# Selections signalled share by share, with a wait inside each group of them, in a graph network layer

## The chip, the cores and the metric

The kernel runs on one core of a Trainium2 chip. The metric is the device time of one execution in microseconds (us). Below, TensorE is the matmul engine (PE in the profile; PEld is its loading of weights), VectorE is DVE, ScalarE is ACT, GpSimd is POOL, and SyncE (SP) issues DMAs.

## The reference

```python
src, dst = (edge_index[0], edge_index[1])
h = jax.nn.relu(edge_attr @ W1.T + b1)
w = h @ W2.T + b2
msg = w * x[src]
agg = jax.ops.segment_sum(msg, dst, num_segments=x.shape[0])
return jax.nn.relu(x @ Ws.T + bs + agg @ Wn.T + bn)
...
h = jnp.maximum(_layernorm(x, axis=-1), 0.0)
x = x + _L0_gnn_ref(h, edge_index, edge_attr_17, ...)
```

There are 3125 nodes with 96 features and 103125 edges with 17 attributes. The edges are sorted by their destination. Inside the layer `x` is the normalized `h`.

## The kernel before

**Tiles.** An edge tile has 128 edges, a block 4 tiles, a half 4 blocks, a unit 2 halves (k = 0 and 1). There are 202 blocks: 25 units and 2 blocks more. Every engine has a loop with a body written out by hand, in turns; a turn (u, s) handles block s of unit u, with k = s // 4 and q = s % 4 its place in the half. VectorE's, ScalarE's and SyncE's loops take two units in one pass, TensorE's one.

**An edge block.** TensorE computes layer 1 (line 618), ScalarE its relu (501), TensorE layer 2 (629), VectorE the message, which is the product with the source nodes' rows (854). TensorE then sums the messages by destination with a one-hot matrix (641), and VectorE adds the result into the aggregate (882).

**The source rows** come in two ways. Of a half's 16 tiles GpSimd gathers 13 from HBM with indirect DMAs (421), in some halves 12, of which one more tile is fetched row by row by SyncE's and ScalarE's queues (272) and copied over (337). The last three tiles of each half are selected by TensorE: VectorE writes a selection `pick` for each of 25 groups of nodes (836), a 125x384 matrix of zeros and ones from comparing `srcx` with the group's number, and TensorE multiplies it with the three bf16 parts of the node rows, `h_part`, and sums over the groups in PSUM (656). VectorE brings the sums to SBUF (862).

**Order of the selections.** In the four turns of a half VectorE makes the 25 selections of the next half, one share in each turn: 6, 6, 6 and 7. A share is made in two parts (`picks(..., 0)` and `picks(..., 1)`), with the load of a register (875) between them; the second part has three selections, the first has the rest. In the turn VectorE's order is message, evacuation, offsets `srcx` (823) and attribute residues (809, 815) where the turn has them, one-hot, part 0, register load, part 1, aggregate. TensorE has 75 selection matmuls in a half, spread over its four turns; those of the first turn use groups 0 to 17.

**Signals.** `pick_done` is raised once in a half, by the last selection (838). TensorE waits for it ahead of the first selection matmul of the half (650). The selections of a half are written to `pick[k]`, of which there are two; VectorE waits on `peg_done` before it writes one again (831), and on `pick_done` before it writes `srcx[k]` again (822).

**SyncE's queue** issues in program order: for each half the transpose of the attribute stack (346), which waits for `stack_done`, the attributes two halves on (305), the sources for the selections (314), row fetches, and the indices for the gathers (324), which wait for the gathers that used the buffer before (323).

Of the kernel before, what the change touches and what calls it, by code (L numbers as in the profile page):

```python
# [8 lines left out]
HALF = 4  # L9
# [20 lines left out]
NC = N // NP  # L30
# [25 lines left out]
def peg_before(u, k):  # L56

    return UPEG * u + (0 if k else -PEG[0])


def peg_slices(k):

    work = [(j, c) for j in range(PEG[k]) for c in range(NC)]
    return [work[q * len(work) // HALF:(q + 1) * len(work) // HALF] for q in range(HALF)]


def peg_slot(k, q, slot):

    part = peg_slices(k)[q]
    return part[slot * len(part) // SLOTS:(slot + 1) * len(part) // SLOTS]  # L70


def peg_ends(k, q):
# [4 lines left out]
def peg_bank(k, j):  # L78
    return (j + k * PEG[0]) % BANKS


def peg_reuse(k, j):

    order = [peg_bank(a, b) for a in range(2) for b in range(PEG[a])] * 2
    at = UPEG + j + k * PEG[0]
    return next(d for d in range(1, at) if order[at - d] == order[at])


def gnn_layer(nc, x, src, src_rows, row_src, dst, attr, attr_rows, w1, w1_part, b1, w2, ws, wn, out):
# [10 lines left out]
    with ExitStack() as ctx:  # L100
# [3 lines left out]
        def sem(name):  # L104
            return ctx.enter_context(nc.semaphore(name))

        def bank(name, dt=fp32):
# [96 lines left out]
        srcx_done, pick_done, ahi_done, ar_done, amid_done, stack_done = (  # L204
            sem(n) for n in ("srcx_done", "pick_done", "ahi_done", "ar_done", "amid_done", "stack_done"))
# [4 lines left out]
            sem(n) for n in ("l1_done", "relu_done", "l2_done", "msg_done"))  # L210
        hot_done, scat_done, agg_done = (sem(n) for n in ("hot_done", "scat_done", "agg_done"))

        peg_done, evac_done = sem("peg_done"), sem("evac_done")
        row_io, early_done, early_sum = (sem(n) for n in ("row_io", "early_done", "early_sum"))
        own_done, chunk_done, fin_ps, fin_done = (sem(n) for n in ("own_done", "chunk_done", "fin_ps", "fin_done"))
# [7 lines left out]
        def known(i):  # L223
            return isinstance(i, int)

        def wait_count(eng, s, count):

            if not (known(count) and count < 1):
                eng.wait_ge(s, count)
# [47 lines left out]

        NODE_TASKS = -(-NC // 4)  # L280
        assert NODE_TASKS <= 2 * HALF

# [183 lines left out]
        def _(act):  # L466
# [25 lines left out]
            def attr_mid(u, k):  # L492
                act.wait_ge(ar_done, 2 * u + k + 1)
                a.copy(stack[k][:, :, 3 * ED:6 * ED].rearrange("p t (n f) -> p t n f", n=3),  # L494
                       nat_r[:, :, :].unsqueeze(2).broadcast_to([P, HTILES, 3, ED])).then_inc(amid_done, 1)
# [17 lines left out]
            def node_evacuate(i):  # L513
                act.wait_ge(node_ps, i + 1)
                n = min(4, NC - 4 * i)
                a.copy(hT_v[:, 4 * i:4 * i + n, :],
                       ps_g[i % 2][0:D, 0:n * NP].rearrange("p (c n) -> p c n", c=n)).then_inc(node_sb, 1)

            def turn(u, s, last=False, part=None):


                k, q = s // HALF, s % HALF
                early = known(u) and u == 0 and s < HALF
                if part is not None:
                    rows = row_numbers(mybir.EngineType.Activation, part)
                if early:
                    node_evacuate(2 * s)
                relu(u, s)
                if q == 2 and not last:
                    attr_hi(u + 1, k)  # L530
                if q == 3 and not last:
                    attr_mid(u + 1, k)
                if early and 2 * s + 1 < NODE_TASKS:
                    node_evacuate(2 * s + 1)
                if s == OWN_S and not (known(u) and u == 0):
                    own_copy(u - 1)
                if s == STORE_S and not (known(u) and u == 0):
                    store(u - 1)
                if part is not None:
                    row_gathers(act, part, rows)  # L540
# [4 lines left out]
            for s in range(UNIT):  # L545
# [7 lines left out]
                turn(0, s)  # L553
            act.wait_ge(node_sb, NODE_TASKS)
            act.wait_ge(own_rows, 1)
# [30 lines left out]
        def _(pe):  # L586
# [59 lines left out]
            def gather(u, s, slot):  # L646

                k, q = s // HALF, s % HALF
                if q == 0 and slot == 0:
                    pe.wait_ge(pick_done, 2 * u + k + 1)  # L650
                for j, c in peg_slot(k, q, slot):
                    ps = ps_g[peg_bank(k, j)]
                    if c == 0:
                        wait_count(pe, evac_done, peg_before(u, k) + j - peg_reuse(k, j) + 1)
                    at = PMAX - PEG[k] + j
                    last = mm(ps[:, 0:NPARTS * D], pick[k][:, c, at * TILE:(at + 1) * TILE],  # L656
                              h_part[:, c].rearrange("p n f -> p (n f)"), start=(c == 0), stop=(c == NC - 1))
                    if c == NC - 1:
                        last.then_inc(peg_done, 1)

            def turn(u, s, last=False):
# [9 lines left out]
                for j in range(BLOCK):  # L671
                    if not (known(u) and UNIT * u + s < 2):
                        scatter(*((u, s - 2) if s >= 2 else (u - 1, s + UNIT - 2)), j)
                    if not (early or last):
                        gather(u, s, BLOCK + j)
                if early and 2 * s + 1 < NODE_TASKS:
                    node_task(2 * s + 1)

            for s in range(UNIT):
# [3 lines left out]
                if s == HALF:  # L683
                    pe.wait_ge(h_parts, 1)
                    pe.wait_ge(node_sb, NODE_TASKS)
                    pe.wait_ge(outside_ready, 1)

                    for k in range(2):
                        last = mm(ps_count, outside[:, k:k + 1], ones[:, 0:1], start=(k == 0), stop=(k == 1))
# [45 lines left out]
        def _(dve):  # L735
# [15 lines left out]
            for q, (c0, c1) in enumerate(CHUNKS):  # L751
                dve.wait_ge(x_in[q], 32)
                for c in range(c0, c1):
                    last = v.bn_stats(stats[:, c, :], x_sb[:, c, :])
# [16 lines left out]
            for (c0, _), (dve_cols, _, _) in zip(CHUNKS, SHARES):  # L771
                c1 = c0 + dve_cols
                for c in range(c0, c1):
                    last = v.tensor_scalar(tmp_n[:, c, :], x_sb[:, c, :], stat[:, 1, c:c + 1], stat[:, 3, c:c + 1],
                                           ALU.subtract, ALU.mult)
# [42 lines left out]
            def src_offsets(u, k):  # L818

                h = 2 * u + k  # L820
                dve.wait_ge(srcb_in[k], 16 * (u + k))
                wait_count(dve, pick_done, h - 1)
                v.tensor_scalar(srcx[k][:, :], srcb[k][:, :], first[0:NP, 0:1], None,  # L823
                                ALU.subtract).then_inc(srcx_done, 1)
                dve.wait_ge(srcx_done, h + 1)

            def picks(u, k, q, part):

                h = 2 * u + k
                if q == 0 and part == 0:  # L830
                    wait_count(dve, peg_done, peg_before(u - 1, k) + PEG[k])
                cols = slice((PMAX - PEG[k]) * TILE, PICKS)
                c0, c1 = NC * q // HALF, NC * (q + 1) // HALF
                mid = c1 - PICKS_LATE
                for c in range(mid, c1) if part else range(c0, mid):
                    last = v.tensor_scalar(pick[k][:, c, cols], srcx[k][:, cols], float(c), None, ALU.is_equal)  # L836
                if q == HALF - 1 and part:
                    last.then_inc(pick_done, 1)

            def message(u, s, pos=None):  # L840
# [43 lines left out]
            def turn(u, s, last=False, pos=None):  # L884
# [18 lines left out]
                if q == 0 and more:  # L903
                    src_offsets(nu, nk)
# [174 lines left out]
```

## Time and profile before

| | |
|---|---|
| median of 3 runs | 867.91 us (867.21 to 868.91) |
| the profiled execution | 868.65 us, of which the span of the trace is 866.6 us |
| TensorE matmul / weight load busy | 789.0 / 712.5 us |
| VectorE busy | 574.0 us |
| GpSimd busy | 637.3 us |
| ScalarE busy | 230.0 us |
| granted TensorE clock | 0.995 of full speed |

Busy shares count an engine's instructions without what its sequencer does between them. The waits say what ended an engine's idle time; the timeline gives start and duration of single instructions or of rows of like ones.

### The profile page before, as it was taken

The page shows a single profiled execution, that of the slowest core. Times are in us where ns is not written, and L with a number is a line of the kernel's source. Part 1 is how long each engine was busy: PE and PEld are TensorE (multiplying, and loading weights), DVE is VectorE, ACT ScalarE, POOL GpSimd, SP SyncE. Part 2 cuts the span into 40 slices and gives each one's busy share as a digit, 9 for nine tenths or more (in the row PEclk, how much of TensorE's full clock was granted, in tenths as well). Part 3 has the DMA queues.
Part 4 walks back from the last instruction along what each step waited for, and adds up shares of the span by engine and source line. Part 5 has one row for each costly group of instructions (what it writes and reads, how often), then busy time and mean ns, then how long its engine had stood idle before and what let it go on. Part 6 is the DMA issues. An engine that isn't in the chain of part 4 may idle for free.

```text
span 866.6 us, 27963 instructions
## 1 busy us (share of the span) xinstructions
PE 789.0 (91%) x7240; PEld 712.5 (82%) x7240; DVE 574.0 (66%) x2283; ACT 230.0 (27%) x355; POOL 637.3 (74%) x663
## 2 busy tenths in 40 slices
PE   0679899999999999999999999999999999999996
PEld 0568788888888888888888888888888888888885
DVE  6666566666666666666666667666666666666664
ACT  2622222222222223222222223222222222222221
POOL 4777777777777777777777777777777777777770
PEclk9999999999999999999999999999999999999997
DMA  7633554464453453353353354353454354354350
GB/s 196 118 78 79 93 110 85 83 116 90 93 110 85 87 113 85 83 116 86 83 116 88 82 117 89 82 117 87 82 115 89 82 112 91 83 110 94 82 115 20
DMA packets 161441, 83.27 MB, mean 96 GB/s; under 512 B 137095, under 2 KB 150138, under 8 KB 161368
## 3 DMA queue, kind: packets, MB, share of 16 engines
q1 hardware_dynamic: 136392, 49.41, 25.3%
q0 software_dynamic: 20704, 31.84, 19.1%
q10 hardware_dynamic: 4272, 1.38, 0.7%
q14 instruction: 68, 0.56, 0.2%
q8 instruction: 5, 0.08, 0.0%
HBM read 52.84 MB, written 2.40 MB: 64 GB/s over the span
## 4 chain that ended last, share of the span: by engine, by line
PE 58%; issue 11%; DVE 10%; POOL 8%; SPq 7%; DMA 2%; DVEq 2%; ACT 0%; POOLq 0%
PE ps_g L656 35%; PE ps_l L629 12%; POOL gathered L421 8%; PE ps_ag L641 7%; DVE pick L836 6%; SPq L272 4%; PE ps_l L618 3%; SPq L346 2%; DVEq L875 1%; DVE gathered L862 1%; SPq L265 1%; DMA gathered<-h_rows,idx 1%; DMA x_sb<-x_in 1%; PE ps_l L610 1%; DVE nat_r L809 1%
## 5 line engine op out<-in xcount | busy, mean ns | idle before, releaser
L421 POOL DMA_INDIRECT gathered<-h_rows,idx x647 | 628.5, 971 | 202.7 <-issue 187.5
L656 PE MATMUL ps_g<-h_part,pick 125*128 125x288 bf16 x3675 | 674.5, 286 | 33.2 <-DVE pick L836 33.2
L656 PEld LDWEIGHTS ps_g<-h_part,pick 125*128 125x128 bf16 x3675 | 354.6, 115 | 55.5 <-issue 40.9
L629 PE MATMUL ps_l<-w_sb,relu 97*128 97x96 f32 x1616 | 291.6, 264 | 1.9 <-ACT relu L501 1.9
L629 PEld LDWEIGHTS ps_l<-w_sb,relu 97*128 97x128 f32 x1616 | 266.8, 193 | 23.7 <-DVE msg L854 1.8
L836 DVE TENSOR_SCALAR pick<-srcx 125x384 bf16<-125x384 f16 x1250 | 267.1, 279 | 13.0 <-issue 12.9
L641 PEld LDWEIGHTS ps_ag<-hot,msg 128*96 128x96 f32 x1616 | 230.0, 165 | 30.3 <-issue 5.7
L854 DVE TENSOR_TENSOR msg<-ps_l,gathered 128x384 f32<-128x384 f32 x202 | 112.3, 556 | 190.9 <-PE ps_l L629 173.1
L501 ACT ACTIVATE relu<-ps_l 96x512 f32<-96x512 f32 x202 | 119.8, 594 | 429.3 <-PE ps_l L618 337.5
L641 PE MATMUL ps_ag<-hot,msg 128*96 128x32 f32 x1616 | 225.5, 222 | 6.2 <-DVE aggT L882 5.6
L618 PE MATMUL ps_l<-stackT,w_s 122*96 122x512 bf16 x202 | 78.3, 388 | 5.3 <-DMA stackT<-stack 4.5
L862 DVE TENSOR_REDUCE gathered<-ps_g 128x96 f32<-128x288 f32 x147 | 65.8, 447 | 20.8 <-issue 20.8
L489 ACT CAST stack<-nat 128x816 bf16<-128x816 f32 x52 | 45.8, 880 | 98.2 <-DMA nat<-attr_half 98.2
L494 ACT CAST stack<-nat_r 128x816 bf16<-128x816 f32 x52 | 45.6, 877 | 79.4 <-DVE nat_r L809 79.4
L869 DVE TENSOR_TENSOR hot<-local,iota_f 128x128 f32<-128x128 f32 x202 | 57.9, 286 | 0.0
L934 DVE SCALAR_TENSOR_TENSOR fin_sb<-ps_l,x_sb 125x96 f32<-125x96 f32 x25 | 6.4, 258 | 48.6 <-PE ps_l L629 47.8
L882 DVE TENSOR_TENSOR aggT<-aggT,ps_ag 96x32 f32 x202 | 34.8, 172 | 2.2 <-PE ps_ag L641 1.7
L618 PEld LDWEIGHTS ps_l<-stackT,w_s 122*96 122x96 bf16 x202 | 25.0, 124 | 11.0 <-DMA stackT<-stack 4.9
L815 DVE TENSOR_TENSOR stack<-nat_r,stack 128x272 bf16<-128x272 f32 x51 | 22.8, 447 | 2.4 <-ACT stack L494 0.7
L809 DVE TENSOR_TENSOR nat_r<-nat,stack 128x272 f32<-128x272 f32 x52 | 22.8, 438 | 1.5 <-ACT stack L489 1.5
L823 DVE TENSOR_SCALAR srcx<-srcb,first 125x384 f16<-125x384 int32 x50 | 22.3, 447 | 0.0
L591 PE MATMUL ps_l<-dstf,ones 1*128 1x204 f32 x2 | 1.0, 604 | 17.1 <-DVE dstf L787 17.1
(71 smaller groups left out, 116.3 us busy)
## 6 DMA issues: line engine op xcount, KB each, us to landing
row_sb<-h_rows SPq DMA_DIRECT2D x960, 0.4 KB
gathered<-h_rows,idx POOLq DMA_INDIRECT x647
srcb<-src_rows SPq DMA_DIRECT2D x51, 187.5 KB
row_sb<-h_rows ACTq DMA_DIRECT2D x576, 0.4 KB
nat<-attr_half SPq DMA_DIRECT2D x52, 136.0 KB
out_rows<-fin_sb ACTq DMA_DIRECT2D x24, 46.9 KB
x_sb<-x_in SPq DMA_DIRECT2D x1, 1050.0 KB
idx<-src_half SPq DMA_DIRECT2D x52, 8.0 KB
```

The source lines that it names most:

```text
L421: pool.indirect_dma_start(g_sb[k][:, j, :], None, h_dram[:, :], bass.IndirectOffsetOnAxis(ap=idx_sb[k][:, j:j + 1], axis=0)).then_inc(gath ...
L489: a.copy(stack[k][:, :, 0:3 * ED].rearrange("p t (n f) -> p t n f", n=3), nat[k][:, :, :].unsqueeze(2).broadcast_to([P, HTILES, 3, ED])).t ...
L494: a.copy(stack[k][:, :, 3 * ED:6 * ED].rearrange("p t (n f) -> p t n f", n=3), nat_r[:, :, :].unsqueeze(2).broadcast_to([P, HTILES, 3, ED] ...
L501: a.activation(r_sb[s % 2][0:D, :], ps_l1[s % 2][0:D, :], ACT.Relu).then_inc(relu_done, 1)
L618: mm(ps_l1[s % 2][0:D, :], w1_s[:, :], stackT[k][0:KS, q * BLOCK:(q + 1) * BLOCK, :].rearrange("k t e -> k (t e)"), start=True, stop=True) ...
L629: last = mm(ps_l2[s % 2][:, j * D:(j + 1) * D], r_sb[s % 2][:, j * TILE:(j + 1) * TILE], w2_sb[:, :], start=True, stop=True)
L641: last = mm(ps_ag[0:D, 0:WIN], msg[s % 2][:, j, :], hot[s % 2][:, j, :], start=(j == 0), stop=(j == BLOCK - 1))
L656: last = mm(ps[:, 0:NPARTS * D], pick[k][:, c, at * TILE:(at + 1) * TILE], h_part[:, c].rearrange("p n f -> p (n f)"), start=(c == 0), sto ...
L836: last = v.tensor_scalar(pick[k][:, c, cols], srcx[k][:, cols], float(c), None, ALU.is_equal)
L854: v.tensor_tensor(msg[s % 2][:, :, :], ps_l2[s % 2][:, 0:BLOCK * D].rearrange("p (j f) -> p j f", j=BLOCK), g_sb[k][:, q * BLOCK:(q + 1) * ...
L862: v.tensor_reduce(g_sb[k][:, HTILES - PEG[k] + j, :], ps_g[peg_bank(k, j)][:, 0:NPARTS * D].rearrange("p (n f) -> p f n", n=NPARTS), AX.X, ...
L869: v.tensor_tensor(hot[s % 2][:, :, :], local[:, bass.ds(b * BLOCK, BLOCK)].unsqueeze(2).broadcast_to([P, BLOCK, WIN]), iota_f[:, 0:WIN].un ...
```

## The change

Two things are changed. `pick_done` is raised by the last selection of each of the four shares, and TensorE waits for three shares at the head of the half and for the fourth at the head of its second turn. And after the second selection of each part VectorE raises a new semaphore, `pick_pair`, and waits for it, if another selection follows in that part. As a part has three selections or four, that is two waits in each turn. The counts that VectorE waits for before it rewrites `srcx` follow the new numbering.

```diff
+def picks_before(h, q):
+
+    return HALF * (h - 1) + 1 + q
+
+
+def pairs_before(h, q):
+
+    return 2 * HALF * (h - 1) + 2 * q
...
+        pick_pair = sem("pick_pair")
...
+        assert max(c for k in range(2) for j, c in peg_slices(k)[0]) < NC * (HALF - 1) // HALF
...
                 if q == 0 and slot == 0:
-                    pe.wait_ge(pick_done, 2 * u + k + 1)
+                    pe.wait_ge(pick_done, picks_before(2 * u + k, HALF - 1))
+                if q == 1 and slot == 0:
+                    pe.wait_ge(pick_done, picks_before(2 * u + k, HALF))
...
-                wait_count(dve, pick_done, h - 1)
+                wait_count(dve, pick_done, picks_before(h - 1, 0))
...
-                for c in range(mid, c1) if part else range(c0, mid):
+                chunks = range(mid, c1) if part else range(c0, mid)
+                for c in chunks:
                     last = v.tensor_scalar(pick[k][:, c, cols], srcx[k][:, cols], float(c), None, ALU.is_equal)
-                if q == HALF - 1 and part:
+                    if c - chunks[0] == 1 and c + 1 in chunks:
+                        last.then_inc(pick_pair, 1)
+                        dve.wait_ge(pick_pair, pairs_before(h, q) + part + 1)
+                if part:
                     last.then_inc(pick_done, 1)
```

## Rows read from the trace of the kernel before

**Rows 1.** The page: busy us by engine; the chain that ended last, by engine.

```profile
PE 789.0 (91%) x7240; PEld 712.5 (82%) x7240; DVE 574.0 (66%) x2283; ACT 230.0 (27%) x355; POOL 637.3 (74%) x663
...
PE 58%; issue 11%; DVE 10%; POOL 8%; SPq 7%; DMA 2%; DVEq 2%; ACT 0%; POOLq 0%
```

**Rows 2.** TensorE's waits (us, times, longest): whole run, then 658.8 to 724 us.

```profile
PE ps_g L656 <- DVE pick L836: 33.2, 48, 1.4
...
PE ps_g L656 <- DVE pick L836: 2.7, 4, 0.9
PE ps_ag L641 <- DVE aggT L882: 0.3, 1, 0.3
```

**Rows 3.** The gathers: group on the page, durations (ns), GpSimd's waits before them.

```profile
L421 POOL DMA_INDIRECT gathered<-h_rows,idx x647 | 628.5, 971 | 202.7 <-issue 187.5
...
L421 POOL DMA_INDIRECT gathered<-h_rows,idx x647: 940/944/2689, 21.6 to 846.1; - x162
...
POOL gathered L421 <- issue: 187.5, 615, 0.3
```

**Rows 4.** Timeline (start, us, instruction, idle before) at the head of a half.

```profile
703.76 1.50 POOL L421 DMA_INDIRECT gathered<-h_rows,idx  x1 [0.30 <-issue]
...
703.87 1.27 DVE L836 TENSOR_SCALAR pick<-srcx 125x384 bf16<-125x384 f16 x7
...
704.23 0.38 PE L618 MATMUL ps_l<-stackT,w_s 122*96 122x512 bf16 x1
...
705.27 0.42 PE L656 MATMUL ps_g<-h_part,pick 125*128 125x288 bf16 x2 [0.47 <-DVE pick L836]
```

**Rows 5.** Two long gathers; the gathers' busy time (count) in the first 100 us.

```profile
85.92 1.39 POOL L421 DMA_INDIRECT gathered<-h_rows,idx  x1 [0.30 <-issue]
...
834.25 1.33 POOL L421 DMA_INDIRECT gathered<-h_rows,idx  x1 [0.30 <-issue]
...
0.00:100.00 100.00, 60.87 (x58) 1.00 0.53 116
```

**Rows 6.** Last gather of a half's third block and its message: 7th and 50th half.

```profile
143.07 0.94 POOL L421 DMA_INDIRECT gathered<-h_rows,idx  x1 [0.30 <-issue]
...
147.70 0.56 DVE L854 TENSOR_TENSOR msg<-ps_l,gathered 128x384 f32<-128x384 f32 x1 [2.06 <-PE ps_l L629]
...
838.39 1.17 POOL L421 DMA_INDIRECT gathered<-h_rows,idx  x1 [0.30 <-issue]
...
849.00 0.56 DVE L854 TENSOR_TENSOR msg<-ps_l,gathered 128x384 f32<-128x384 f32 x1 [1.12 <-PE ps_l L629]
```

**Rows 7.** Timeline at two passes of VectorE's loop, four halves apart.

```profile
658.71 0.46 DVE L862 TENSOR_REDUCE gathered<-ps_g 128x96 f32<-128x288 f32 x1 [2.06 <-issue]
...
721.93 0.42 PE L656 MATMUL ps_g<-h_part,pick 125*128 125x288 bf16 x2 [0.92 <-DVE pick L836]
...
723.89 0.46 DVE L862 TENSOR_REDUCE gathered<-ps_g 128x96 f32<-128x288 f32 x1 [2.00 <-issue]
724.54 0.56 DVE L854 TENSOR_TENSOR msg<-ps_l,gathered 128x384 f32<-128x384 f32 x1 [0.19 <-DVE gathered L862]
725.01 0.62 DVE L823 TENSOR_SCALAR srcx<-srcb,first 125x384 f16<-125x384 int32 x1
725.67 0.45 DVE L815 TENSOR_TENSOR stack<-nat_r,stack 128x272 bf16<-128x272 f32 x1
```

**Rows 8.** The last message; SyncE's waits, 600 to 866 and 100 to 200; ScalarE's for attributes.

```profile
859.14 0.56 DVE L854 TENSOR_TENSOR msg<-ps_l,gathered 128x384 f32<-128x384 f32 x1 [3.55 <-DMA gathered<-row_sb]
...
SPq L343 <- DVE stack L815: 13.1, 13, 1.7
...
SPq L323 <- DMA gathered<-h_rows,idx: 4.5, 1, 4.5
...
ACT stack L489 <- DMA nat<-attr_half: 98.2, 48, 5.7
```

**Rows 9.** The selections: count, duration min/median/max (ns), first and last start.

```profile
L836 DVE TENSOR_SCALAR pick<-srcx x1250: 240/254/497, 25.9 to 851.4; 125x384 bf16<-125x384 f16 x179
```

## The prediction

> **What bounds the kernel now.** I read the page's busy line and chain first, then the waits by engine, then single turns in the timeline, and last the distances between the queues that run side by side.
>
> The chain puts 58% on TensorE, 10% on VectorE, 8% on GpSimd and 7% on SyncE's queue, so several engines are near the bound [rows 1]. TensorE is idle for little after the start. Its one repeated wait is for the selections: 33.2 us in 48 waits, one at the head of each half [rows 2]. A turn shows it: the first layer's matmul starts at 704.23, the row of seven selections runs from 703.87 to 705.14, and TensorE's first selection matmul starts at 705.27 after 0.47 us idle [rows 4]. So the last selection's end sets that matmul, 0.13 us later.
>
> GpSimd looks 74% busy, but the 0.30 us between two gathers is its own issue: 187.5 us in 615 gaps, none over 0.3 [rows 3]. So gathers start 0.94 + 0.30 = 1.25 us apart. From 21.6 to 846.1 it never stops. 647 gathers at 1.25 us are 809 us of the 825.5 us between its first start and its last end, and the other 17 us are gathers longer than the median of 0.944: 628.5 - 647 x 0.944 = 17.7 us of holds, 60.9 - 58 x 0.944 = 6.1 of them in the first 100 us [rows 3, 5]. **GpSimd is a second bound, as full as TensorE**, although nobody is shown waiting for it.
>
> Why nobody waits is in the distance from the gather that fills the third block of a half to the message that reads it. In the seventh half it is 147.70 - (143.07 + 0.94) = 3.7 us; in the 50th it is 849.00 - (838.39 + 1.17) = 9.4 us [rows 6]. TensorE is the slower of the two by 0.13 us a half, so GpSimd's lead grew by 5.8 us.
>
> Four halves, one pass of VectorE's loop, take 723.89 - 658.71 = 65.2 us [rows 7]. In it TensorE waits 2.7 us for selections and 0.3 for aggregates [rows 2], so its own work is 62.2. GpSimd issues 51 gathers: 51 x 1.25 = 63.8, plus its holds. SyncE's queue waits for stacks 13.1 us in the last 266 [rows 8], 3.2 in 65.2, so its work is 62.0. **Three chains lie within 2 us of each other.**
>
> **The change part by part.**
>
> *The early signal.* TensorE's wait at the head of a half asks for three quarters of the selections, made 4 us earlier; the fourth is asked for a turn (3.8 us) later, when it has been done for some 3 us. All 33.2 us of idle go, and nothing else is queued behind that wait. What is late next is GpSimd, SyncE or VectorE.
>
> *The waits on VectorE.* Two in each turn, eight in each half, on the engine's own semaphore. Their price from rows: message to offsets, no wait between, start 0.09 us before the end of the former (724.54 + 0.56 = 725.10 against 725.01); offsets to residue, with a wait on its own result, start 0.04 after it (725.01 + 0.62 = 725.63 against 725.67) [rows 7]. So a wait costs 0.13 us, 0.26 a turn. From below it is bounded by 0; at twice the price, 0.52 a turn, an ordinary turn would still cover it, and the loop boundary below would lose another 0.5. Behind each stand the rest of the selections, the aggregate and the next message. In an ordinary turn VectorE then idles 1.1 to 2.1 us for TensorE's second layer [rows 6], which covers 0.26, and the earlier TensorE (0.47 here) as well.
>
> The Trainium skill, page "VectorE: DVE Perf Modes", section "The DRAIN you can't avoid", says that a semaphore after each operation costs nothing, since the pipe empties in any case. The trace differs: seven selections of 254 ns median take 1.27 us together [rows 4, 9], so they overlap. By the page the waits would be free and the sum the same, as they are covered.
>
> *Where that cover is gone.* At VectorE's loop boundary it stands 2.00 us between the last selection's turn and the evacuation, for nothing that the profile shows, and TensorE then waits 0.3 us for the aggregate of that turn [rows 2, 7]. Here the selection wait was hiding VectorE: with TensorE 0.92 us earlier [rows 7] and VectorE 4 x 0.13 later, the wait becomes 0.3 + 0.9 + 0.5 = 1.7 us. There are ten such boundaries, so TensorE's side saves 33.2 - 10 x 1.4 = 19 us and no more.
>
> *The gap for GpSimd.* The gather at 703.76 took 1.50 us. It ended at 705.26, 0.12 after the row of seven selections (705.14) [rows 4], so it was held for as long as that row lasted. Another beside a row took 1.17 us [rows 6]. With a gap after two selections I let a long hold shrink to that common short one, 0.23 us. Of holds of 0.39 to 0.56 us there are eight, from 85.92 to 834.25, 0.49 on average (the first and the last are in [rows 5]): 8 x 0.26 = 2.1 us. The short ones I leave. Bounds: all holds after the first 100 us vanish, 11.6 us; or none does, as the gaps give GpSimd nothing; below that, more holds (a rival).
>
> *Sum.* TensorE without its wait is faster than GpSimd, so it uses up GpSimd's lead until the distance is back at 3.7 us, where it stood when GpSimd was last near: 5.8 us. After that GpSimd sets the pace, and its pace improves by the 2.1 us. The last message waits 3.55 us for a tile that SyncE's queue delivers [rows 8]; that tail follows from the last stack and the last gathers, so it moves with both. 5.8 + 2.1 = 7.9 us. The profiled execution took 868.65 us (866.6 of span and 2.05 around it), 0.74 over the median; its 860.75 is **860.0 us** on the scale of the median of 867.91.
>
> **The rivals.**
>
> *A. GpSimd bound, as above:* 860.0. For it: 615 gaps and none long. Against: its lead of 9.4 us is wide.
>
> *B. The holds go.* If every hold after 100 us vanishes, 5.8 + 11.6 = 17.4, near the 19 of TensorE's side: 850. For it: each part of a row leaves a gap. Against: the 1.17 us gathers got in between two selections already.
>
> *C. The gap gives GpSimd nothing.* Only the lead is used up: 862.1. For it: a gap of some 0.1 us may be too short for a gather that has been held. The Trainium skill, page "SBUF — State Buffer", section "Who interferes with whom", says that the pair of ports is held per instruction by whoever issued first. By that rule there would be a turn for GpSimd between any two selections already and the wait would add none. The hold to the row's end speaks against it, the other one for it.
>
> *D. SyncE's queue takes the place of the selections.* When GpSimd was near, from 100 to 200 us, this queue was blocked 4.5 us on gathers [rows 8]. That is 2.9 in 65.2, nearly all of its slack of 3.2. Attributes load behind its transposes, and ScalarE waited for them 98.2 us in 48 waits [rows 8], with its relu queued behind. If the queue can't follow, the pace stays near 65.2: 867. Against: attributes that come late are needed by ScalarE only two turns on, and blocks become fewer the later the queue is itself.
>
> *E. Slower: more holds.* GpSimd now sets the pace, so each hold counts in full, and more, shorter rows let it collide in both directions. If half of some 184 turns had a hold of 0.23 us, that is 21.2 us in place of 11.6, 9.6 more; less the 5.8 of the lead it is 3.8 slower: 872. It decides from 5.8 us of added holds on, 25 more of 0.23.
>
> **How the numbers follow.** Chances: A 0.5, B 0.13, C 0.17, D 0.12, E 0.08. Predicted is A, 860.0. The range takes in C, most of B and the better half of D: 850 to 866.3. A measurement of this kernel tells 0.2% (1.7 us) from no change. Faster are A, B, C and little of D, 0.80; the same most of D, 0.12; slower E, 0.08.
>
> **What the profile after would show.** The wait of the selection matmul for selections falls from 33.2 us to about nothing: else the early signal failed. Two starts of selections in each turn come after the former's end, by 0.04 us: else the price of the wait is wrong. The distance of [rows 6] stays near 3.7 us to the end: if it still grows, TensorE is the bound and I was wrong on GpSimd. GpSimd's mean falls by a few ns and no gather beside a row takes 1.5 us: else C. TensorE's wait for the aggregate grows to some 1.7 us at ten boundaries. If TensorE waits for relu or a transposed stack instead, it is D. What would make it wrong most easily is the holds, as they depend on how the two queues fall against each other.

## The result, and the profile after

The changed kernel takes 894.17 us (median of 6 runs, 892.73 to 895.51), the kernel before 866.93 beside it (6 runs, 865.88 to 868.91): 1.0309 times as long, with an interval of 1.0292 to 1.0326. Forecast was 860.0, in a range that ended at 866.3. The profiled execution took 893.36 us with a span of 891.4, which is 24.8 us more than before, and its mean granted clock is 0.951 where it was 0.995.

The page first: busy time, the row of the granted clock in 40 slices, the chain by engine, and three groups that answer to [rows 1] and [rows 3].

```profile
PE 812.9 (91%) x7240; PEld 728.3 (82%) x7240; DVE 623.0 (70%) x2283; ACT 229.6 (26%) x355; POOL 630.8 (71%) x663
...
PEclk9989999998998998998998998998998998998997
...
PE 72%; issue 9%; DVE 8%; POOL 4%; DVEq 3%; DMA 2%; SPq 2%; ACT 0%; POOLq 0%
...
L433 POOL DMA_INDIRECT gathered<-h_rows,idx x647 | 622.0, 961 | 235.3 <-issue 186.3
...
L851 DVE TENSOR_SCALAR pick<-srcx 125x384 bf16<-125x384 f16 x1250 | 319.2, 285 | 95.5 <-issue 81.5
...
L653 PE MATMUL ps_ag<-hot,msg 128*96 128x32 f32 x1616 | 233.2, 228 | 41.2 <-DVE aggT L900 40.5
```

Three things are new. The granted clock dips in every third slice. TensorE is busy 23.9 us longer with the same 7240 matmuls. VectorE's selections (line 836 before, 851 now) have 81.5 us of idle ahead of them, for nothing that the profile shows. The waits by engine for the whole run answer to [rows 2] and [rows 3]:

```profile
DVE pick L851 <- issue: 81.5, 196, 1.2
...
POOL gathered L433 <- DVE msg L872: 42.6, 30, 3.1
PE ps_ag L653 <- DVE aggT L900: 40.5, 21, 3.5
...
DVE gathered L880 <- issue: 31.2, 10, 3.3
```

TensorE's wait of 33.2 us for the selections is gone. In its place it waits for the aggregate, 40.5 us where the whole run before had 5.6. GpSimd, which never stopped before, now waits 42.6 us for messages: it is no longer a bound at all. And the ten idle stretches ahead of VectorE's evacuation, its loop boundaries, come to 31.2 us.

The timeline of VectorE shows one such boundary (start, duration, instruction, idle before it). It answers to [rows 4] for the row of seven selections and to [rows 7] for the boundary.

```profile
672.05 0.94 DVE L851 TENSOR_SCALAR pick<-srcx 125x384 bf16<-125x384 f16 x4
673.22 0.85 DVE L851 TENSOR_SCALAR pick<-srcx 125x384 bf16<-125x384 f16 x3 [0.23 <-issue]
674.00 0.17 DVE L900 TENSOR_TENSOR aggT<-aggT,ps_ag 96x32 f32 x1
677.23 0.46 DVE L880 TENSOR_REDUCE gathered<-ps_g 128x96 f32<-128x288 f32 x1 [3.06 <-issue]
...
679.36 0.71 DVE L851 TENSOR_SCALAR pick<-srcx 125x384 bf16<-125x384 f16 x3
680.56 0.76 DVE L851 TENSOR_SCALAR pick<-srcx 125x384 bf16<-125x384 f16 x3 [0.48 <-issue]
681.23 0.18 DVE L900 TENSOR_TENSOR aggT<-aggT,ps_ag 96x32 f32 x1
```

Seven selections take 2.02 us from 672.05 to 674.07. In the rows of the prediction they took 1.27, but ahead of the ten boundaries of the kernel before they took 1.27 to 1.68, so the row there is 0.3 to 0.8 us longer. A part of three takes 0.71 at the least: with starts 0.17 apart it would be 2 x 0.17 + 0.25 = 0.59, so the wait inside it costs 0.12. But between the two parts there is another 0.48, and the idle stretch at the boundary has grown from 2.00 to 3.06. TensorE at the same place:

```profile
677.95 0.41 PE L670 MATMUL ps_g<-h_part,pick 125*128 125x288 bf16 x2
681.56 0.50 PE L653 MATMUL ps_ag<-hot,msg 128*96 128x32 f32 x2 [3.20 <-DVE aggT L900]
...
682.56 0.91 PE L670 MATMUL ps_g<-h_part,pick 125*128 125x288 bf16 x3
...
684.89 0.63 PE L630 MATMUL ps_l<-stackT,w_s 122*96 122x512 bf16 x1
...
689.83 0.38 PE L630 MATMUL ps_l<-stackT,w_s 122*96 122x512 bf16 x1
```

TensorE idles 3.20 us, and after that three selection matmuls take 0.91 where they take 0.53, and layer 1 takes 0.63 where it takes 0.38. The view by stretches (busy time by engine, then the granted clock, the third number from the end) says why:

```profile
678.00:680.00 2.00, 0.36 (x4) 0.05 (x1) 1.93 (x7) 0.00 (x0) 0.79 (x1) 1.00 0.12 25
680.00:680.40 0.40, 0.00 (x0) 0.00 (x0) 0.07 (x1) 0.00 (x0) 0.26 (x1) 1.00 0.00 0
680.40:681.50 1.10, 0.00 (x0) 0.00 (x0) 0.82 (x4) 0.00 (x0) 0.94 (x1) 0.50 0.78 171
681.50:687.20 5.70, 5.64 (x29) 4.82 (x30) 2.64 (x9) 1.55 (x3) 4.18 (x6) 0.50 0.79 166
687.20:690.00 2.80, 2.80 (x29) 2.56 (x28) 1.76 (x6) 0.00 (x0) 2.19 (x3) 0.99 0.26 63
```

While TensorE is idle, its clock falls from 2.4 to 1.2 GHz, and it stays there to 687.2, 5.6 us into the work that follows. This stands at each of the ten boundaries, 68.3 us apart.

**Where the 24.8 us come from.** By the starts of layer 1 in TensorE's timeline, the half that contains VectorE's loop boundary now takes 21.2 us (676.09 to 697.33), where it took 16.7. The three other halves of that pass take 47.0 together, where they took 48.5. From the first such half to the tenth it is 812.39 - 198.13 = 614.3 us, where it was 785.90 - 198.03 = 587.9: nine passes of 2.9 us each, 26.4 in all. What stands before the first is level, and what comes from the tenth on is 1.7 us shorter; 26.4 + 0.1 - 1.7 is the 24.8. So the early signal does what it was made for in the halves without a boundary, and the ten with one lose more than twice what it brings there.

### The profile page after: what moved, and what is told of

Same layout as the page of the kernel before. It is cut to its first block, busy times and chain, and to the rows that moved or that the text cites. A ratio compares the mean times of both kernels' runs of the same rounds, so it can differ in the third digit from the quotient of the medians.

```text
span 891.4 us, 28363 instructions
## 1 busy us (share of the span) xinstructions
PE 812.9 (91%) x7240; PEld 728.3 (82%) x7240; DVE 623.0 (70%) x2283; ACT 229.6 (26%) x355; POOL 630.8 (71%) x663
## 3 DMA queue, kind: packets, MB, share of 16 engines
q1 hardware_dynamic: 136392, 49.41, 24.8%
## 4 chain that ended last, share of the span: by engine, by line
PE 72%; issue 9%; DVE 8%; POOL 4%; DVEq 3%; DMA 2%; SPq 2%; ACT 0%; POOLq 0%
PE ps_g L670 42%; PE ps_l L641 14%; PE ps_ag L653 10%; PE ps_l L630 4%; POOL gathered L433 4%; DVE pick L851 3%; DVEq L893 2%; DVE gathered L880 1%; DVE hot L887 1%; DMA gathered<-h_rows,idx 1%; SPq L283 1%; DVE srcx L837 1%; PE ps_l L622 1%; DVE nat_r L823 1%; DVE aggT L900 1%
## 5 line engine op out<-in xcount | busy, mean ns | idle before, releaser
L433 POOL DMA_INDIRECT gathered<-h_rows,idx x647 | 622.0, 961 | 235.3 <-issue 186.3
L670 PE MATMUL ps_g<-h_part,pick 125*128 125x288 bf16 x3675 | 696.6, 292 | 0.0
L851 DVE TENSOR_SCALAR pick<-srcx 125x384 bf16<-125x384 f16 x1250 | 319.2, 285 | 95.5 <-issue 81.5
L670 PEld LDWEIGHTS ps_g<-h_part,pick 125*128 125x128 bf16 x3675 | 368.0, 118 | 16.0
L653 PEld LDWEIGHTS ps_ag<-hot,msg 128*96 128x96 f32 x1616 | 236.2, 170 | 76.9 <-issue 52.3
L641 PE MATMUL ps_l<-w_sb,relu 97*128 97x96 f32 x1616 | 295.5, 266 | 0.2 <-ACT relu L513 0.2
L641 PEld LDWEIGHTS ps_l<-w_sb,relu 97*128 97x128 f32 x1616 | 273.2, 197 | 24.1 <-issue 0.6
L653 PE MATMUL ps_ag<-hot,msg 128*96 128x32 f32 x1616 | 233.2, 228 | 41.2 <-DVE aggT L900 40.5
L880 DVE TENSOR_REDUCE gathered<-ps_g 128x96 f32<-128x288 f32 x147 | 65.8, 448 | 31.3 <-issue 31.2
L630 PE MATMUL ps_l<-stackT,w_s 122*96 122x512 bf16 x202 | 80.6, 399 | 6.4 <-DMA stackT<-stack 4.4
L630 PEld LDWEIGHTS ps_l<-stackT,w_s 122*96 122x96 bf16 x202 | 25.8, 128 | 12.9 <-DMA stackT<-stack 4.8
L823 DVE TENSOR_TENSOR nat_r<-nat,stack 128x272 f32<-128x272 f32 x52 | 22.4, 431 | 1.3 <-ACT stack L501 1.3
```

Of the source, the lines that this page charges most:

```text
L433: pool.indirect_dma_start(g_sb[k][:, j, :], None, h_dram[:, :], bass.IndirectOffsetOnAxis(ap=idx_sb[k][:, j:j + 1], axis=0)).then_inc(gath ...
L630: mm(ps_l1[s % 2][0:D, :], w1_s[:, :], stackT[k][0:KS, q * BLOCK:(q + 1) * BLOCK, :].rearrange("k t e -> k (t e)"), start=True, stop=True) ...
L641: last = mm(ps_l2[s % 2][:, j * D:(j + 1) * D], r_sb[s % 2][:, j * TILE:(j + 1) * TILE], w2_sb[:, :], start=True, stop=True)
L653: last = mm(ps_ag[0:D, 0:WIN], msg[s % 2][:, j, :], hot[s % 2][:, j, :], start=(j == 0), stop=(j == BLOCK - 1))
L880: v.tensor_reduce(g_sb[k][:, HTILES - PEG[k] + j, :], ps_g[peg_bank(k, j)][:, 0:NPARTS * D].rearrange("p (n f) -> p f n", n=NPARTS), AX.X, ...
```

## Experiments

Each is the changed kernel with one edit, unless it says otherwise, and is timed beside the kernel before. The ratio is to the kernel before as it was timed in the same series (866.9 to 868.1 us). The time of the changed kernel is that of above, 1.0309. Short names are used from here on: the idle of VectorE's **boundary** is the sum over its ten boundaries, the **aggregate wait** is TensorE's for the whole run, and the gathers' **holds** are their busy time less 647 x 0.944 us, as in the prediction.

| kernel | us | ratio to before | boundary | aggregate wait | holds |
|---|---|---|---|---|---|
| before | 866.93 | 1 | 20.8 | 5.6 | 17.7 |
| changed | 894.17 | 1.0309 [1.0292, 1.0326] | 31.2 | 40.5 | 11.2 |
| shares only | 869.14 | 1.0017 [1.0, 1.0034] | 20.2 | 21.1 | 25.0 |
| waits only | 921.49 | 1.0618 [1.0585, 1.065] | 29.2 | 22.4 | 12.0 |
| register load first | 872.18 | 1.0044 [1.0013, 1.0076] | 30.9 | 38.0 | 12.0 |
| last wait left out | 868.18 | 1.0011 [0.9979, 1.0042] | 28.1 | 34.8 | 10.6 |
| waits in turns 1 and 4 | 883.64 | one run | 29.9 | 38.0 | 14.6 |
| waits in turns 1 to 3 | 861.55 | 0.9932 [0.9907, 0.9956] | 21.0 | 25.7 | 15.3 |
| waits in turns 2 and 3 | 860.50 | 0.9895 [0.9864, 0.9925] | 21.3 | 23.0 | 15.6 |
| the same, load first | 861.97 | 0.9907 [0.9872, 0.9942] | 21.9 | 24.9 | 17.4 |

**The two parts of the change alone.** First the shares, without the waits:

```diff
-                    if c - chunks[0] == 1 and c + 1 in chunks:
-                        last.then_inc(pick_pair, 1)
-                        dve.wait_ge(pick_pair, pairs_before(h, q) + part + 1)
```

> The change without its waits inside the rows of selections: shares signalled, no pick_pair. Theory 1 (the waits are what costs): VectorE's rows are back at 1.27 us for seven, its idle at the loop boundary at 2.0 us, TensorE waits there 0.3 + 0.9 = 1.2 us for the aggregate and its clock stays at 1. The forecast's GpSimd bound then decides: 866.9 - 5.8 = 861, with the distance from the last gather of a third block to its message back near 3.7 us at the end; if GpSimd is no bound, 848. Theory 2 (the early signal costs, since TensorE's wait for selections was a cushion for VectorE's loop boundary): the wait for the aggregate stays near 3 us and the clock still halves, 885 to 894.

Then the waits, with TensorE's old wait for the whole half:

```diff
-                    pe.wait_ge(pick_done, picks_before(2 * u + k, HALF - 1))
-                if q == 1 and slot == 0:
                     pe.wait_ge(pick_done, picks_before(2 * u + k, HALF))
```

> The waits inside the rows, with TensorE waiting for all four shares at the head of the half, as before the change. Theory 1: VectorE's row of six takes 1.96 us in place of 1.28, the last selection of a half is some 0.7 us later, and TensorE's wait for selections grows from 33 us by 48 x 0.7 to some 65 us: about 900, with the wait for the aggregate small. Theory 2: 867 to 872, since the waits themselves cost 0.26 us a turn and are mostly covered.

Measured: 869.14 us, which this measurement can't tell from before, and 921.49 us. The whole loss belongs to the waits, and the early signal hides half of it: with the old signal TensorE waits 55.4 us for selections as well. Both expectations missed in size: the first had 861, the second about 900. For the shares alone, the gathers' durations (ns, least, median and longest, then first and last start) and the waits on the critical side read:

```profile
L433 POOL DMA_INDIRECT gathered<-h_rows,idx x647: 940/944/2695, 20.8 to 852.7; - x162
```

```profile
POOL gathered L433 <- issue: 191.9, 629, 0.3
PE ps_ag L653 <- DVE aggT L897: 21.1, 17, 4.5
PE ps_l L641 <- ACT relu L513: 18.0, 16, 2.4
```

GpSimd never stops for more than its own 0.3 us, and TensorE has time to wait for relu and aggregates: **GpSimd is the bound**, as forecast. From its first start to its last end it takes 852.7 + 0.94 - 20.8 = 832.8 us, 7.4 more than before, and its holds are 25.0, 7.3 more. Behind its last gather the span has 13.8 us left (867.4 - 853.6), where it had 19.6: 5.8 less, the lead used up, as much as in the forecast. The distance of [rows 6] shows it too: in the 50th half it is 849.04 - 846.08 = 3.0 us, where it was 9.4 and 3.7 was forecast. And 7.4 - 5.8, less 0.8 for an earlier first gather, is the 0.8 us by which the span grew. The added holds have a place: in each of the ten second turns after a boundary one gather takes 1.46 to 1.98 us (663.67 to 665.65, for one). The gathers there come to 8.1 us over the median in all, where they come to 1.5 in the kernel before.

**Which cost of the wait is it?** The 0.48 us between the parts stands where the register for the window is loaded (line 893). This kernel loads it ahead of both parts:

```diff
-                if more:
-                    picks(nu, nk, q, 0)
                 if adds:
                     at = window(qu, qs)
+                if more:
+                    picks(nu, nk, q, 0)
                 if more:
                     picks(nu, nk, q, 1)
```

> The changed kernel with VectorE's register load moved ahead of the first part of the selections, so that no load stands behind a wait. Theory 1 in its close form (a wait keeps VectorE's sequencer from running ahead, so the load is no longer hidden by selections): the 0.4 to 0.5 us idle between the two parts goes, a row of six takes some 1.5 us, the wait for the aggregate at the loop boundary falls from 3.2 us by about 0.9 (two turns), and the time is 875 to 885; below 2 us of wait the clock may stay up, 860. If the load has nothing to do with it: 894.

Measured: 872.18 us, 22 less than the changed kernel. VectorE's timeline at one boundary:

```profile
659.70 1.88 DVE L851 TENSOR_SCALAR pick<-srcx 125x384 bf16<-125x384 f16 x7
661.50 0.18 DVE L900 TENSOR_TENSOR aggT<-aggT,ps_ag 96x32 f32 x1
664.68 0.46 DVE L880 TENSOR_REDUCE gathered<-ps_g 128x96 f32<-128x288 f32 x1 [3.00 <-issue]
```

The row of seven is shorter by 0.14 us and the gap within it is gone; in the turns after the boundary part of it comes back ahead of the first part (0.2 to 0.9 us), so that 47.0 of the 81.5 us of idle ahead of selections are left. The boundary's own idle is unchanged at 3.0. So the exposed load is one cost, and the longer boundary is another one, which that load doesn't explain. The 22 us are not the price of the load, though: the aggregate wait fell by 2.5 only, where 0.9 at each boundary was expected. Most of them are the granted clock. It is halved at seven boundaries of ten, at five of these half as long, and stays up at the others; the stretches from 399 and from 729 us show one of each kind:

```profile
399.00:407.00 8.00, 6.18 (x34) 5.30 (x35) 3.88 (x16) 1.55 (x3) 5.90 (x7) 0.57 0.70 150
729.00:739.00 10.00, 6.82 (x64) 6.03 (x63) 6.10 (x21) 1.71 (x3) 7.49 (x8) 1.00 0.47 99
```

**What the granted clock costs.** Before TensorE's aggregate wait, in one turn of each unit of the loop, 24 matmuls that nobody reads keep it busy, in the place of most of the idle stretch:

```diff
+                    if s == UNIT - 1 and not known(u):
+                        for _ in range(24):
+                            mm(ps_l1[0][0:D, 0:NPARTS * D], h_part[:, 0, 0],
+                               h_part[:, 0].rearrange("p n f -> p (n f)"), start=True, stop=True)
                     wait_count(pe, agg_done, b)
```

> The changed kernel with 24 more matmuls (96x288, results unused) on TensorE ahead of the wait for the aggregate in the second turn of each unit, some 3 us of work where it stood idle 3.2 us at VectorE's loop boundary. It parts the idle time from the clock. If the halved clock after the idle time costs what lies between 21.25 us for that half and 15.2 of plain work plus 3.2 of idle, that half falls to some 18.4 us and the granted clock stays at 1; the other unit of each pass, which had no idle time there, gets 3 us longer, and the whole is some 905 us. If the clock is no cause, that half stays at 21 us.

Measured: 908.92 us in one run, which is no verdict on the time, as the added work stands in each unit, also in those without a boundary. The reading is the half with the boundary:

```profile
690.37 0.38 PE L630 MATMUL ps_l<-stackT,w_s 122*96 122x512 bf16 x1
...
693.55 3.11 PE L654 MATMUL ps_l<-h_part 125*96 125x288 bf16 x24 [0.90 <-DVE hot L891]
...
698.20 0.38 PE L630 MATMUL ps_l<-stackT,w_s 122*96 122x512 bf16 x1
```

```profile
680.00:702.00 22.00, 21.10 (x196) 19.10 (x195) 14.07 (x50) 5.20 (x8) 14.87 (x16) 1.00 0.39 87
```

The clock stays at 1.00, the mean of the run is 0.992, and layer 1 takes 0.38 us again. The halves with a boundary take 19.2 us in the mean of ten, of which 3.1 are the added matmuls and 0.9 the idle left: 15.2 of own work, where the changed kernel has 21.2 - 3.2 = 18.0. **The halved clock costs 2.8 us at each boundary**, which is half of the 5.6 us worked at half speed, and not much less than the wait that brought it about.

**One wait of eight left out**, that in the second part of the fourth turn, the last before VectorE's loop branches:

```diff
-                    if c - chunks[0] == 1 and c + 1 in chunks:
+                    if c - chunks[0] == 1 and c + 1 in chunks and not (part and q == HALF - 1):
```

> The changed kernel without one of the eight waits of a half: the last one, in the second part of the fourth turn, the last wait on its own selection ahead of the loop's branch. Theory A (the branch's fetch starts when the sequencer gets there, and that wait holds it back): VectorE's idle at the boundary falls from 3.1 to about 2.1 to 2.4 us, TensorE's wait there from 3.2 to some 2.2, and the halved clock mostly goes: 872 to 880. Theory B (the boundary is longer because the loop's code is): it stays at 3.1 us and the time at 892.

Measured: 868.18 us, 26 less than the changed kernel for an eighth of the waits. TensorE's timeline at the first, the third and the ninth boundary, and the view by stretches with the granted clock:

```profile
204.51 0.50 PE L653 MATMUL ps_ag<-hot,msg 128*96 128x32 f32 x2 [3.13 <-DVE aggT L900]
...
339.57 0.35 PE L653 MATMUL ps_ag<-hot,msg 128*96 128x32 f32 x2 [2.63 <-DVE aggT L900]
...
730.21 0.33 PE L653 MATMUL ps_ag<-hot,msg 128*96 128x32 f32 x2 [3.03 <-DVE aggT L900]
```

```profile
196.00:213.00 17.00, 13.87 (x106) 11.96 (x105) 8.97 (x33) 2.95 (x6) 12.98 (x14) 0.80 0.45 98
264.00:281.00 17.00, 14.09 (x105) 12.20 (x103) 8.22 (x32) 2.81 (x6) 13.04 (x14) 0.80 0.47 97
332.00:345.00 13.00, 10.37 (x82) 8.96 (x81) 6.58 (x25) 2.74 (x5) 9.55 (x11) 0.87 0.50 110
345.00:850.00 505.00, 484.51 (x4544) 439.44 (x4542) 366.96 (x1377) 131.44 (x202) 375.14 (x394) 1.00 0.45 95
```

The first three boundaries have the halved clock, the other seven don't, though their idle stretches are nearly the same: 2.6 to 3.1 us in the first three, 2.6 to 3.0 in the others, 3.2 to 3.5 in the changed kernel. Seven times 2.8 is 19.6 of the 26 us; the aggregate wait, 34.8 in place of 40.5, is another 5.7. So what the one wait saves is little, and what the clock gives back with it is much. The boundary's idle is 28.1 us in all: 2.8 each, where 2.1 to 2.4 was expected. The last wait alone makes only 0.3 us of the longer boundary.

**Where the waits stand.** Three kernels keep only some turns' waits, with the counts of `pick_pair` made to fit:

```diff
-                    if c - chunks[0] == 1 and c + 1 in chunks:
+                    if c - chunks[0] == 1 and c + 1 in chunks and q in (1, 2):
```

> The changed kernel with the waits inside the rows only in the second and third turn of a half, none in the fourth and the first, which stand on both sides of VectorE's loop boundary. Theory 1 (the cost is made at the loop boundary: a longer branch there, the rows around it, and the halved clock after TensorE's idle time): VectorE's idle at the boundary is back at 2.0 us, TensorE waits 0.8 to 1.8 us there as without any waits, no clock is lost, and the time is that without waits or less, 862 to 869, with fewer holds of GpSimd than without waits. Rival: the waits cost in every turn alike, so half of them cost half: about 880.

The same with `q in (0, 3)`, the two turns on either side of the loop boundary:

> The complement: the waits only in the fourth and the first turn of a half. Theory 1: all of the cost is here, 3.1 us idle at the boundary, a wait of some 3.2 us of TensorE and the halved clock: 885 to 894. Rival (cost spread over all turns): about 880, with half the loss.

And with `q < HALF - 1`, all but the fourth turn, the last of the loop's body:

> The changed kernel with its waits in the first three turns of a half and none in the fourth, the turn that ends at VectorE's loop boundary. If only waits ahead of the branch lengthen the boundary, VectorE's idle there is back at 2.0 to 2.2 us; the first turn's longer row (2.0 us in place of 1.3) then adds 0.7 to TensorE's wait of about 1.1 us without waits there: 1.8 us, with no clock lost. GpSimd is the bound again, with fewer holds: 858 to 863. If the time comes out like the changed kernel's (892), the first turn alone was the cause.

Measured: 860.50, 883.64 and 861.55 us. The number of waits is the same in the first two, and they lie 23 us apart. The boundary's idle is 21.3 and 21.0 us without the fourth turn's waits, the 20.8 of before, and 29.9 with them. So it is the place of the waits, and not the longer code of the loop, that lengthens the boundary. In the first of the three kernels a boundary reads:

```profile
585.18 1.46 DVE L851 TENSOR_SCALAR pick<-srcx 125x384 bf16<-125x384 f16 x7
586.56 0.17 DVE L900 TENSOR_TENSOR aggT<-aggT,ps_ag 96x32 f32 x1
588.89 0.46 DVE L880 TENSOR_REDUCE gathered<-ps_g 128x96 f32<-128x288 f32 x1 [2.16 <-issue]
```

```profile
L433 POOL DMA_INDIRECT gathered<-h_rows,idx x647: 940/944/3054, 22.1 to 844.5; - x162
```

```profile
PE ps_ag L653 <- DVE aggT L900: 23.0, 18, 4.9
...
PE ps_l L641 <- ACT relu L513: 13.5, 10, 2.4
```

This kernel, with half of the waits, behaves as the prediction had described. GpSimd is the bound and takes 844.5 + 0.94 - 22.1 = 823.3 us, 2.1 less than before, and behind its last gather 14.7 us are left (860.1 - 845.4) instead of 19.6. With 0.5 for the later first gather that is -2.1 - 4.9 + 0.5 = -6.5, the whole difference of the spans, and the distance of [rows 6] is 3.3 us at the end. Against the shares alone its holds are 9.4 us less (25.0 to 15.6), which is the worth of the waits for GpSimd; 7.3 of them are in the second turns after a boundary, where 0.8 us of the 8.1 are left. **It beats both kernels**, the one before by 1.0%, with an interval clear of 1.

The register load ahead of both parts, in this kernel too (`q in (1, 2)` and the edit of above together):

> As the one before (waits in the second and third turn only), with the register load ahead of the selections. Theory 1: in those turns VectorE had idle time to cover the exposed load, so this gains little: within 3 us of the one before. The row of six there takes 1.5 us in place of 2.0. The candidate for a kernel faster than both, 860 to 866.

Measured: 861.97 us, 0.9907 [0.9872, 0.9942], no better. A row of six with waits is about 1.5 us instead of 2.0 and more, but in these turns VectorE has idle time anyway, so nobody was waiting for it. This kernel also answers a question on the holds: without the exposed load there is no long pause between the two parts, and the holds are 17.4 us (628.2 - 610.8). So 7.6 of the 9.4 us go with the waits alone.

**Is GpSimd the bound before the change too?** In two kernels every fourth gather of the looped units fetches 32 rows instead of 128, which leaves out source rows, so that less is gathered than the reference needs. One is the shares alone, the other the kernel before:

```diff
+                    rows = 32 if j % 4 == 0 and not known(u) else P
                     pool.indirect_dma_start(
-                        g_sb[k][:, j, :], None, h_dram[:, :],
-                        bass.IndirectOffsetOnAxis(ap=idx_sb[k][:, j:j + 1], axis=0)
+                        g_sb[k][0:rows, j, :], None, h_dram[:, :],
+                        bass.IndirectOffsetOnAxis(ap=idx_sb[k][0:rows, j:j + 1], axis=0)
```

> Shares signalled, no waits, and every fourth gather of GpSimd (after the first unit) fetches 32 rows in place of 128, so that its output is not the reference's. If GpSimd is what bounds the kernel with shares alone, the time falls well below 869, towards TensorE's side: 845 to 855, with TensorE's waits for relu and SyncE's for gathers mostly gone. If SyncE's queue or VectorE is the bound, it stays within 3 us of 869.

> The kernel before with the same short gathers (its output is not the reference's). TensorE with its wait for selections is the bound there, with 4 to 9 us of lead on GpSimd's side after the first 200 us: the time falls by little, 862 to 868. If GpSimd were the bound already, it would fall as far as the kernel with shares.

Measured: 859.85 us (0.9924 [0.99, 0.9948]) and 860.02 us (0.9919 [0.9899, 0.994]). Both fell alike, the first by 9.3 from the shares alone, the second by 7.6. This does not tell the two apart, and both lie outside what was expected. In the shares alone GpSimd still never stops, and from its first start to its last end it takes 820.3 us instead of 832.8, so that it can be the bound there still. A short gather takes 0.86 us instead of 0.94, so GpSimd was relieved by little; and in the kernel before, TensorE's wait for selections fell as well, from 33.2 to 26.9 us, with the gathers' busy time down from 628.5 to 619.8. That fits with gathers also slowing the rows of selections that they run beside, but no run isolates it. That GpSimd is the bound of the shares alone rests on its own rows above, not on this pair.

Not shown: what in VectorE's instruction stream makes the boundary longer. Not tried: a second PSUM tile for the sums by destination, with which TensorE would not have to wait for the aggregate of the turn before.

## Why the prediction was wrong

**The bounds.** TensorE, GpSimd and SyncE's queue within 2 us of each other, and a distance of 9.4 us that can only be used once: right for kernels without waits beside the boundary. In the shares alone and with waits in turns 2 and 3, 5.8 and 4.9 us of lead are used and the distance ends at 3.0 and 3.3 us, where 3.7 was forecast. The sums of the spans above are no further test, as first start, length and rest add up to a span in any case. In the changed kernel itself that distance is 10.5 us at the end (875.40 - 864.94), so GpSimd did not set its pace.

**The early signal.** Right: all 33.2 us of that wait go, in each kernel that has it.

**The waits on VectorE: here the prediction failed.** It priced a wait by the gap between two instructions, 0.13 us, and that is what it is (0.12). It missed what a wait does to the instructions behind it. Before, the register load between the two parts cost VectorE little (12.9 us in 38 stretches in the whole run) and the loop's boundary 2.1 us. With waits before them, the load adds some 0.48 us in a turn and the boundary grows by 1.0 us. Behind each wait the prediction named the selections, the aggregate and the message; the register load stands on the next line of the code and was not named. The edits show that both costs hang on where the waits and the load stand. That the instruction stream had dealt with load and branch while selections were still running, and can't do so behind a wait, fits with this but is argued: the profile does not record the sequencer, and one wait less ahead of the branch gave back only 0.3 of the 1.0 us. The page "VectorE: DVE Perf Modes" of the Trainium skill, section "The DRAIN you can't avoid", finds a semaphore after each of eight copies in a row free of cost. Here it is not: 0.12 us between two overlapping selections, and several times as much where a register load or a branch follows.

In an ordinary turn even 0.7 us more are covered, as the prediction said they would be: those halves got shorter, 47.0 instead of 48.5 us for three.

**Where that cover is gone.** The place was right, with the selection wait as a cover for VectorE's lateness, but the size was wrong: 1.7 us was forecast and 3.2 to 3.5 measured, 1.0 of the difference being the longer boundary. And a term was missing altogether, **the granted clock**. After an idle stretch of 3.2 us the matmuls run at 1.2 GHz for another 5.6 us, which costs 2.8. The sum for TensorE's side was 33.2 - 10 x 1.4 = 19 us saved; with 10 x (2.9 + 2.8) it would have been 24 lost, as measured (24.8). The kernel before keeps the full clock from 100 to 850 us, with no idle stretch of TensorE over 1.5 us in that time, so the fall could not be read off its rows; that idle was to be collected from 48 short stretches into ten longer ones could. The Trainium skill, page "TensorE: Matmul & The Clock Gate", section "HAM oscillation — how this bites in real kernels", tells of a kernel whose wait in each iteration sends the clock down each time; the trace of the changed kernel agrees, with 0.50 at ten boundaries of ten, while in the kernel with one wait left out the clock falls at three of ten.

**The gap for GpSimd.** Forecast were 2.1 us of 17.7, and the holds in the changed kernel are 11.2, in the one with waits in turns 2 and 3 15.6, 2.1 less. That agreement is luck in part, as it is the sum of two changes that were not forecast. The shares alone raise the holds to 25.0: this is the mechanism of rival E, which was wrongly tied to the waits. With the waits in turns 2 and 3 they are 9.4 us lower again. How the two queues fall against each other moves the holds too, so that this is a difference between kernels and not a price per wait. "The gap gives GpSimd nothing" (C, 862.1) was wrong on both counts, as the shares alone take 869.1. The Trainium skill, page "SBUF — State Buffer", section "Who interferes with whom", has the ports held per instruction. By that a wait between two would add no turn for GpSimd; the 7.6 to 9.4 us speak against it for rows of overlapping selections.

**The rivals.** B (850) needed a loss of all holds, and did not come. D shows up as the relu waits of 13.5 and 18.0 us with the waits in turns 2 and 3 and in the shares alone, and as longer waits of ScalarE for attributes (153.9 and 161.1 us, where they were 98.2). It doesn't set the time, as GpSimd never stops in these two and the distance ends near the forecast's. E ended on the right side, for another reason: holds fell where it had them rise. No rival had VectorE's boundary as the bound with a price over 1.7 us, and the chance of 0.08 for slower was too small for a change that adds eight waits in each half to an engine on which TensorE waits 0.13 us after its last selection.

## What to carry to other kernels

Here a wait of an engine on its own result cost the gap between two instructions, and besides it time at the register load and at the loop's boundary behind it, which had been hidden or shorter. List what stands behind each new wait, and put the wait in a turn in which the engine idles anyway and no branch follows; here the same number of waits costs 1.8% in the turns beside the loop boundary (one run) and gains 1.0% in the others. A short idle stretch that is removed in many places and collected in a few is not the same sum: look at how long the longest becomes, as TensorE's clock may fall in it.

## What the runs showed of the hardware

The halved clock does not follow the length of the idle stretch alone. In the changed kernel it comes at ten boundaries of ten at 3.2 to 3.5 us. With one wait of eight left out it comes at 2.63 us and stays away at 3.03, and with the register load first it comes at 2.45 and stays away at 3.18. Ten executions of the kernel with one wait left out have a mean clock of 0.972 to 0.990 and take 865 to 878 us. And in the kernel with waits in turns 1 to 3 it comes at some boundaries and not at others, which all have 1.7 to 2.0 us of idle. Three boundaries of that kernel in TensorE's timeline, and its stretches:

```profile
398.75 0.33 PE L653 MATMUL ps_ag<-hot,msg 128*96 128x32 f32 x2 [1.95 <-DVE aggT L900]
...
464.50 0.33 PE L653 MATMUL ps_ag<-hot,msg 128*96 128x32 f32 x2 [1.95 <-DVE aggT L900]
...
528.24 0.33 PE L653 MATMUL ps_ag<-hot,msg 128*96 128x32 f32 x2 [1.83 <-DVE aggT L900]
```

```profile
397.00:403.00 6.00, 4.25 (x26) 3.66 (x27) 3.69 (x14) 0.49 (x1) 4.47 (x6) 0.72 0.63 133
403.00:526.00 123.00, 120.91 (x1135) 109.64 (x1134) 89.68 (x336) 33.22 (x52) 93.41 (x98) 1.00 0.45 94
526.00:533.00 7.00, 5.17 (x34) 4.19 (x33) 3.79 (x17) 0.59 (x1) 5.17 (x7) 0.76 0.58 118
```

The boundary at 464.50 lies in the stretch with the full clock, the two others in those with 0.72 and 0.76, after the same idle. What decides between them stays open. It falls without any waits on VectorE too, as in the shares alone at 335 us, after 1.85 us of idle. So of the 26 and 22 us by which one wait less and the load first beat the changed kernel, most is the clock's, and need not come back in another kernel.

A gather of 32 rows is at most 9% shorter than one of 128 (0.86 and 0.94 us).
